# Delta-rule scan: key norms summed on TensorE, one copy moved to VectorE, preparation steps moved by one block

## The chip, the cores and the metric

The kernel runs on one core of one Trainium2 chip. The time is what the device takes for one execution of the whole program, in microseconds (us). Each engine of the core (TensorE, VectorE, ScalarE, GpSimd, SyncE) runs its own list of instructions in order; they wait for each other through semaphores. In the profile the engines are PE (PEld is TensorE's loading of stationary operands), DVE, ACT, POOL and SP.

## The reference, cut to what matters

The input is 8 sequences of 1024 tokens, 256 wide, with 16 heads of 16. Before the scan stand two layer norms and a projection to q, k, v and beta; behind it an output projection, a residual and a mixture of 64 experts. Those stages are untouched. The scan is

```
k = k / max(norm(k), 1e-6)              # per token and head, over 16 elements
S = zeros(b, NH, 16, 16)
for each token t:
    retrieval = S_t @ k_t
    S = S + outer(beta_t * (v_t - retrieval), k_t)
    o_t = S @ q_t
```

The 8 x 16 = 128 pairs of sequence and head are the 128 partitions; each holds its own 16 x 16 state S.

## The kernel before, in words

**Tiling.** `scan` walks the 1024 tokens in 16 windows of 64 tokens; a window is 16 blocks of 4 tokens, so there are 256 blocks. In a block the four updates are taken together: a small triangular system `X` (4 x 4 for each element of beta, made from the products of the keys with each other) turns the four differences `v - S k` into the four vectors `U` that are added to the state. The state itself lies in PSUM as two halves `S[0]` and `S[1]`. Windows 0, 1, 14 and 15 (and some others, by engine) are written out; the middle ones run in a loop of two windows per turn: for VectorE and GpSimd windows 2 to 13, for TensorE and ScalarE windows 2 to 11.

**A block on VectorE** (`window` in the vector section): `retrieve(0)` multiplies half 0 of S by the four keys (L967), `reduce(0)` sums over j, with -v as a 17th element (L979), `retrieve(1)`, `apply_x(0)` (L987), `reduce(1)`, `sum_x(0)` (L996), `expand(0)` (the outer product of U and k, L1001), and the last three for half 1. `free(0)`, `free(1)` and `free(2)` are places where one piece of the next window's preparation may stand: behind `retrieve(0)`, ahead of `expand(0)`, and behind `expand(1)`.

**The same block on the others.** TensorE's `update(n)` adds the four outer products of each half to S by multiplying with the identity (L647); it waits for `expand` (semaphores outer0, outer1) and for ScalarE's copy of the old state (Sc_ready). VectorE's next `retrieve(0)` waits for `update` (S_ready). ScalarE copies U out of PSUM (`copy_u`, L505) when a block's `expand(1)` is done, and then the state before the update (`copy_state`, L556). GpSimd multiplies U (`in_block`, L852) and the state (L870) with q for the outputs, which TensorE sums in `outputs` (L654), half a pair of blocks behind each `update`. TensorE also projects later windows (`project`, L701) and turns x in odd blocks 5 to 11 (`turn_x`, L690).

**The preparation of window w+1 during window w**, by block number:

| step | engine, line | block before | block now |
|---|---|---|---|
| sigmoid of beta, squares of k (`begin`) | ScalarE L491, L493 | 2 | 2 |
| sum of squares over 16 elements | VectorE L897, now TensorE | 3 | 3 |
| square root (`norms`) | ScalarE L498 | 3 | 4 |
| maximum, reciprocal, k times it (`normalize`) | VectorE L903, L906, L909 | 4 | 5 |
| products of keys, of queries and keys (`pairs`) | GpSimd L794 | 4 to 8 | 5 to 9 |
| their sums G over j (`sum_g`) | TensorE L712 | 6, 7, 8 | 7, 8, 9 |
| copies of beta and of G (`copy_g`) | ScalarE L538, L541 | 8 | 9 |
| sums H over j (`sum_h`) | TensorE L721 | 9 to 13 | 10 to 14 |
| 12 steps that solve for X (`solve`) | GpSimd L813 to L843 | 9 to 15 | 10 to 15 |

The steps of a block stand at its end in each engine's list. What TensorE does for block b behind `update(b)` therefore runs while VectorE is in block b+1, and so does most of GpSimd's work. The table is written by hand, as these numbers:

```
SQUARES = 3
NORMS = 3
NORMALIZE = 4
PAIRS_AT = 4
G_AT, G_PARTS = 6, 3
H_AT, H_PARTS = 9, 5
G_COPY = 8
SOLVE = 9
SOLVE_GROUPS = ((0,), (1, 2), (3, 4), (5, 6), (7, 8), (9,), (10, 11))
```

X is read first by `apply_x(0)` of block 0 of the next window, which waits for the last solve step (x_ready).

Of the kernel before, what the change touches and what calls it, by code (L numbers as in the profile page):

```python
# [319 lines left out]
def scan(nc, m, w, x, lanes_dram, scan_dram):  # L320

    with ExitStack() as c:
# [32 lines left out]
        ss, inv = sb("ss", [P, WIN]), sb("inv", [P, WIN])  # L355
# [17 lines left out]
        Hp = GH[:, NB * PAIRS:NB * (PAIRS + QPAIRS)].rearrange("p (n c) -> p n c", c=QPAIRS)  # L373
        tp = O[:, P:3 * P].rearrange("p (k b t) -> p k b t", k=KC, b=2)
# [21 lines left out]
        NORMS = 3  # L396
        NORMALIZE = 4
        PAIRS_AT = 4
        PAIR_GROUPS = ((0,), (1, 2), (3,), (4,), (5, 6))
        G_AT, G_PARTS = 6, 3  # L400
        H_AT, H_PARTS = 9, 5
# [5 lines left out]
        G_COPY = 8  # L407
        SOLVE = 9
        SOLVE_GROUPS = ((0,), (1, 2), (3, 4), (5, 6), (7, 8), (9,), (10, 11))
# [76 lines left out]
        def _(act):  # L486
# [8 lines left out]
            def norms(w):  # L495

                act.wait_ge(ss_ready, w + 2)
                act.activation(inv[:], ss[:], ACT.Sqrt).then_inc(norm_ready, 1)  # L498

            def copy_u(n, i):  # L500

                act.wait_ge(outer_ready[1], n + 2)
                if later(n, R):
                    act.wait_ge(o_in_ready, n - R + 2)
                act.copy(U[:, i % R], Up[i % 2]).then_inc(uc_ready, 1)  # L505
# [73 lines left out]
            def window(w, s, p, last=False, normalizes=True, turns=True, projects=True, goes_on=True):  # L579
                for i in range(NB):  # L580
                    n = w * NB + i
                    if i > 0 or later(n, 1):
                        copy_u(n - 1, (i - 1) % NB)
# [50 lines left out]
            copy_u(BLOCKS - 1, NB - 1)  # L634
# [5 lines left out]
        def _(pe):  # L640
# [64 lines left out]

            def sum_g(w, lo, hi):
# [18 lines left out]
            def window(w, s, p, last=False, turns=True, projects=True, goes_on=True):  # L725
                for b in range(NB):
# [17 lines left out]
                    if not last:  # L744
                        if 0 <= b - G_AT < G_PARTS:
                            sum_g(w + 1, (b - G_AT) * HD // G_PARTS, (b - G_AT + 1) * HD // G_PARTS)
# [11 lines left out]
            for k in range(AHEAD):  # L758
                project(0, 0, k)
            sum_g(0, 0, HD)  # L760
# [133 lines left out]
        def _(v):  # L894
            def squares(w):
                v.wait_ge(sq_ready, w + 2)
                v.tensor_reduce(ss[:], sq[:], AX.X, ALU.add).then_inc(ss_ready, 1)  # L897

# [13 lines left out]
            def prepare(w, s, b, k):  # L912

                if b == SQUARES and k == 2:
                    squares(w)
# [35 lines left out]
            def window(w, s, last=False, first=False):  # L951
                for b in range(NB):
# [19 lines left out]
                    def reduce(h, at):  # L972

                        v.wait_ge(step[h], at)
                        if h == 0:
                            v.wait_ge(v_ready, n + 2)
                            if later(n, 2):
                                v.wait_ge(uc_ready, n)
# [25 lines left out]

                    at = n * STEPS
                    retrieve(0)
                    free(0)
# [16 lines left out]
            squares(0)  # L1024
# [8 lines left out]
            window(NWIN - 1, 1, last=True)  # L1033

# [756 lines left out]
```

## Time and profile before

| | |
|---|---|
| median of 3 runs | 2271.07 us (2269.92 to 2274.01) |
| the profiled execution's own time | 2268.18 us |
| its span, first to last instruction | 2266.5 us |
| mean granted TensorE clock | 0.938 |
| VectorE busy | 1700.7 us (75%) |
| TensorE busy | 1825.7 us (81%), loading 1442.3 us (64%) |
| GpSimd busy | 1309.1 us (58%) |
| ScalarE busy | 850.6 us (38%) |

The scan fills the span from about 80 us (the first `retrieve`) to about 1520 us. Busy shares over the whole span mix it with the stages around it, so the scan is read block by block: a block is the time from one `retrieve(0)` to the next. A TensorE multiplication of 32-bit numbers shows as two records; a record of TensorE overlaps the next one, so its cost in a row of them is the distance from start to start and not its length.

### The profile page before, as it was taken

The numbers are of one execution on the slowest core, as the hardware profiler recorded it, in microseconds if no ns is written. First come the engines' busy times: TensorE is split into PE (matmuls) and PEld (weight loads), VectorE is DVE, ScalarE is ACT, GpSimd is POOL, SyncE is SP. The second block draws the span as 40 slices with busy tenths as digits, with TensorE's granted clock in tenths as the row PEclk, the third lists the DMA queues.
The fourth block names the chain that finished last, engine by engine and source line by source line (L and its number), as shares of the span: only waits on it lengthen the run. The fifth ranks groups of instructions, "written<-read, shape, count | busy, mean of one in ns | idle before, by whom it ended". The sixth has DMA issues, their size and how long they took to land. (4 is left out here: it accounts for less than half of the span.)

```text
span 2266.5 us, 39629 instructions
## 1 busy us (share of the span) xinstructions
PE 1825.7 (81%) x11264; PEld 1442.3 (64%) x11264; DVE 1700.7 (75%) x4155; ACT 850.6 (38%) x2348; POOL 1309.1 (58%) x1013
## 2 busy tenths in 40 slices
PE   6488988988989889888888887764688886777775
PEld 3376776767767767677677676654555553666564
DVE  6699999889988988989989999983544454545542
ACT  2245444444444544544544433225133331222221
POOL 0277877868868768678777787747000000455554
PEclk9699999999999999999999999997889998888988
DMA  8212212122122122121311220007352223577773
GB/s 231 94 29 84 66 38 85 30 67 79 34 77 75 38 67 56 57 66 31 94 57 38 66 66 10 10 8 228 94 139 79 75 79 84 146 170 175 182 171 73
DMA packets 280790, 189.69 MB, mean 84 GB/s; under 512 B 177696, under 2 KB 272032, under 8 KB 278560
## 3 DMA queue, kind: packets, MB, share of 16 engines
q1 hardware_dynamic: 261040, 161.28, 24.6%
q0 software_dynamic: 12288, 18.88, 4.9%
q10 hardware_dynamic: 7280, 7.34, 1.0%
q8 instruction: 85, 1.39, 0.2%
q14 instruction: 97, 0.79, 0.1%
HBM read 116.92 MB, written 70.55 MB: 83 GB/s over the span
## 5 line engine op out<-in xcount | busy, mean ns | idle before, releaser
L647 PE MATMUL sc_S<-sc_outer,ident 128*128 128x128 f32 x4096 | 592.3, 292 | 208.4 <-DVE sc_outer L1001 172.5
L647 PEld LDWEIGHTS sc_S<-sc_outer,ident 128*128 128x128 f32 x4096 | 510.7, 197 | 354.3 <-issue 181.3
L870 POOL TENSOR_TENSOR sc_sqp<-sc_Sc,sc_lanes 128x1024 f32<-128x1024 f32 x256 | 519.4, 2029 | 140.2 <-ACT sc_Sc L556 137.1
L979 DVE TENSOR_REDUCE sc_DU<-sc_prod 128x32 f32<-128x544 f32 x512 | 370.5, 724 | 40.8 <-DVE sc_prod L967 37.1
L967 DVE TENSOR_TENSOR sc_prod<-sc_S,sc_lanes 128x512 f32<-128x512 f32 x512 | 351.0, 686 | 53.1 <-PE sc_S L647 31.6
L1001 DVE TENSOR_TENSOR sc_outer<-sc_DU,sc_lanes 128x512 f32<-128x512 f32 x512 | 352.8, 689 | 17.1
L556 ACT COPY sc_Sc<-sc_S 128x128 f32<-128x128 f32 x512 | 191.8, 387 | 388.9 <-DVE sc_prod L967 388.6
L852 POOL TENSOR_TENSOR sc_uq<-sc_U,sc_KQ 128x256 f32<-128x256 f32 x256 | 196.8, 769 | 174.7 <-ACT sc_U L505 174.7
L654 PE MATMUL sc_OT<-ident,sc_sqp 128*128 128x128 f32 x2048 | 272.4, 277 | 0.0
L654 PEld LDWEIGHTS sc_OT<-ident,sc_sqp 128*128 128x128 f32 x2048 | 239.9, 145 | 0.0
L701 PE MATMUL sc_pj<-pj_W,pj_nT 128*128 128x512 f32 x448 | 236.6, 610 | 0.7 <-ACT sc_pj L526 0.7
L1564 POOL DMA_INDIRECT out_dram<-ex_yw,ex_tok_cur x64 | 101.8, 1590 | 145.5 <-DVE ex_tok_cur L1728 66.0
L505 ACT COPY sc_U<-sc_DU 128x64 f32<-128x64 f32 x256 | 54.2, 212 | 305.2 <-DVE sc_outer L1001 303.8
L1587 POOL MEMSET ex_zero<- 128x1 f32 x1 | 0.1, 98 | 287.2 <-POOLq L57 287.2
L996 DVE TENSOR_REDUCE sc_DU<-sc_xprod 128x32 f32<-128x128 f32 x512 | 147.8, 289 | 8.8
L1625 PE MATMUL ex_gu<-ex_xT,wgu 128*96 128x128 f32 x1024 | 149.7, 308 | 1.1 <-ACT ex_xT L1671 0.6
L987 DVE TENSOR_TENSOR sc_xprod<-sc_X,sc_DU 128x128 f32<-128x128 f32 x512 | 141.6, 277 | 4.5 <-POOL sc_X L843 4.4
L1625 PEld LDWEIGHTS ex_gu<-ex_xT,wgu 128*96 128x96 f32 x1024 | 135.9, 188 | 6.9 <-issue 1.7
L721 PEld LDWEIGHTS sc_GH<-sc_hprod,ident 128*128 128x128 f32 x512 | 77.3, 190 | 34.1 <-issue 34.1
L794 POOL TENSOR_TENSOR sc_hprod<-sc_lanes 128x1024 f32<-128x1024 f32 (+1 forms) x64 | 98.5, 1554 | 0.0
L1093 PE MATMUL ao_ps<-ao_w_out_sb,ao_oT 128*128 128x256 f32 x256 | 62.1, 404 | 34.4 <-DMA ao_oT<-scan_dram 33.1
L1612 PE MATMUL ex_tp<-ident,ex_xg 128*128 128x128 f32 x128 | 29.8, 318 | 74.0 <-DMA ex_xg<-rows_dram,ex_tok_cur 73.9
(187 smaller groups left out, 2826.4 us busy)
## 6 DMA issues: line engine op xcount, KB each, us to landing
sc_lanes<-lanes_dram SPq DMA_DIRECT2D x16, 2048.0 KB, 8.0
lanes_dram<-sc_stage SPq DMA_DIRECT2D x112, 256.0 KB, 4.1
wgu<-in_L_ffn_w_gate_dram SPq DMA_DIRECT2D x64, 192.0 KB, 3.1
wgu<-in_L_ffn_w_up_dram SPq DMA_DIRECT2D x64, 192.0 KB, 3.6
wd<-in_L_ffn_w_down_dram SPq DMA_DIRECT2D x64, 192.0 KB, 3.7
rows_dram<-rt_rows SPq DMA_DIRECT2D x16, 640.0 KB, 3.3
scan_dram<-sc_ow SPq DMA_DIRECT2D x16, 512.0 KB, 4.2
x_again<-in_L_attn_x_dram SPq DMA_DIRECT2D x8, 1024.0 KB, 12.1
```

Source lines behind the costliest of these rows:

```text
L556: act.copy(Sc[:, i % RS, :, h * HI:(h + 1) * HI].rearrange("p j i -> p i j"), S[h][:, 0:HI * HD].rearrange("p (i j) -> p i j", j=HD)).then ...
L647: last = pe.matmul(S[h][:, 0:HI * HD].rearrange("p (i j) -> p i j", j=HD), m["ident"][:], outer[:, h, :, t, :], start=False, stop=t == MB ...
L654: return pe.matmul(OT[:, 0:P], piece.rearrange("p r t -> p (r t)"), m["ident"][:], start=start, stop=stop, is_transpose=True)
L701: last = pe.matmul(pj[:], nT[:, u, k, 2 * g:2 * g + 2, :].rearrange("p b t -> p (b t)"), by_head(W[:, k], half), start=False, stop=k == 1, ...
L852: pool.tensor_tensor(uq[:, g, :, r].rearrange("p s (t i) -> p s t i", i=HD), U[:, b % R].rearrange("p i (s o) -> p s o i", o=1) .broadcast ...
L870: pool.tensor_tensor(sqp[:, g, :, r].rearrange("p j (t i) -> p j t i", i=HD), Sc[:, b % RS].rearrange("p j (o i) -> p j o i", o=1) .broadc ...
L967: v.tensor_tensor(prod[:, b % 2, half[h], :, 0:HD], S[h][:, 0:HI * HD].rearrange("p (i o j) -> p i o j", o=1, j=HD) .broadcast_to([P, HI, ...
L979: v.tensor_reduce(diff[b % 2][:, h], prod[:, b % 2, half[h]], AX.X, ALU.add, negate=True).then_inc(step[h], 1)
L987: v.tensor_tensor(xprod[:, h], X[:, s, b, half[h], :].rearrange("p i (a b) -> p i a b", b=MB), diff[b % 2][:, h].rearrange("p i (o b) -> p ...
L996: v.tensor_reduce(Up[b % 2][:, half[h], :], xprod[:, h], AX.X, ALU.add).then_inc(u_ready, 1)
L1001: v.tensor_tensor(outer[:, h], Up[b % 2][:, half[h], :].rearrange("p i (t o) -> p i t o", o=1) .broadcast_to([P, HI, MB, HD]), key, ALU.mu ...
L1625: last = pe.matmul(gu[d][0:FH, g * 2 + f, :], WGU[:, r, g, k, f * FH:(f + 1) * FH], xT[:, d, k, :], start=k == 0, stop=k == KC - 1)
```

## The change: what it does

- VectorE's sum of the squares (L897) goes. TensorE sums them with 16 multiplications by the identity, 64 columns each, behind everything else of block 3.
- The square root, the normalization, the products, the sums G and H and the start of the solve move one block later. The solve's 12 steps are packed in six groups in place of seven.
- ScalarE's `copy_u` goes. VectorE copies U of block n-1 behind `retrieve(0)` of block n, ahead of `reduce(0)`; `reduce(0)` loses its wait for that copy.

Line numbers of the changed kernel differ from those of the profile: `retrieve` is L963, `reduce` L973, the copy L1003, `update` L638, `outputs` L645, `project` L692, the sum of squares L702.

```
-        ss, inv = sb("ss", [P, WIN]), sb("inv", [P, WIN])
+        inv = sb("inv", [P, WIN])
...
+        ss = GH[:, NB * (PAIRS + QPAIRS):NB * (PAIRS + QPAIRS) + WIN]
...
         SQUARES = 3
-        NORMS = 3
-        NORMALIZE = 4
-        PAIRS_AT = 4
+        NORMS = 4
+        NORMALIZE = 5
+        PAIRS_AT = 5
...
-        G_AT, G_PARTS = 6, 3
-        H_AT, H_PARTS = 9, 5
+        G_AT, G_PARTS = 7, 3
+        H_AT, H_PARTS = 10, 5
...
-        G_COPY = 8
-        SOLVE = 9
-        SOLVE_GROUPS = ((0,), (1, 2), (3, 4), (5, 6), (7, 8), (9,), (10, 11))
+        G_COPY = 9
+        SOLVE = 10
+        SOLVE_GROUPS = ((0,), (1, 2), (3, 4), (5, 6, 7), (8, 9), (10, 11))
...
-            def copy_u(n, i):
-
-                act.wait_ge(outer_ready[1], n + 2)
-                if later(n, R):
-                    act.wait_ge(o_in_ready, n - R + 2)
-                act.copy(U[:, i % R], Up[i % 2]).then_inc(uc_ready, 1)
...
+            def sum_squares(w):
+
+                pe.wait_ge(sq_ready, w + 2)
+                pe.wait_ge(KQ_ready, w * MB + 1)
+                for j in range(HD):
+                    last = pe.matmul(ss, m["ident"][:], sq[:, :, j], start=j == 0, stop=j == HD - 1)
+                last.then_inc(ss_ready, 1)
...
                     if not last:
+                        if b == SQUARES:
+                            sum_squares(w + 1)
...
-                v.tensor_reduce(ss[:], sq[:], AX.X, ALU.add).then_inc(ss_ready, 1)
...
                         if h == 0:
                             v.wait_ge(v_ready, n + 2)
-                            if later(n, 2):
-                                v.wait_ge(uc_ready, n)
...
+                    def copy_u(n, b):
+
+                        if later(n, R):
+                            v.wait_ge(o_in_ready, n - R + 2)
+                        v.tensor_copy(U[:, b % R], Up[b % 2]).then_inc(uc_ready, 1)
+
                     at = n * STEPS
                     retrieve(0)
+                    if b > 0 or later(n, 1):
+                        copy_u(n - 1, (b - 1) % NB)
                     free(0)
```

On VectorE, the start of an ordinary block in the loop (S_ready: the state is updated; step0: `retrieve(0)` is done; uc_ready: U is copied; v_ready: -v is in place), before:

```order
L966 ISA
L967 TENSOR_TENSOR sc_prod<-sc_S,sc_lanes 128x32x16 [waits sc_S_ready]
L974 ISA
L976 REGISTER_ALU [waits sc_step0]
L979 TENSOR_REDUCE sc_DU<-sc_prod 128x32 [waits sc_uc_ready,sc_v_ready]
L966 REGISTER_ALU
```

and in the changed kernel:

```order
L962 ISA
L963 TENSOR_TENSOR sc_prod<-sc_S,sc_lanes 128x32x16 [waits sc_S_ready]
L1002 REGISTER_ALU
L1003 COPY sc_U<-sc_DU 128x64 [waits sc_o_in_ready]
L970 ISA
L972 REGISTER_ALU [waits sc_step0]
L973 TENSOR_REDUCE sc_DU<-sc_prod 128x32 [waits sc_v_ready]
```

The copy stands between the product and its sum, and the sum waits for two semaphores in place of three.

On TensorE in the loop, from the outputs of block 3 to the update of block 4 in the changed kernel:

```order
L645 MATMUL sc_OT<-ident,sc_sqp 128x128 x5
L645 MATMUL sc_OT<-ident,sc_uq 128x128 x4
L692 MATMUL sc_pj<-pj_W,pj_nT 128x512
L699 REGISTER_ALU
L700 ISA [waits sc_sq_ready]
L702 MATMUL sc_GH<-sc_sq,ident 128x64 [waits sc_KQ_ready]
L702 MATMUL sc_GH<-sc_sq,ident 128x64 x15
L635 REGISTER_ALU
L636 ISA [waits sc_outer0]
L638 MATMUL sc_S<-sc_outer,ident 128x128 [waits sc_Sc_ready]
```

Before, the update's rows followed the projection's (L692 here, L701 before) directly; the 16 multiplications L702 are new between them.

On GpSimd, the solve's last steps in blocks 13 to 15 with the outputs' work between them (each L852 and L870 begins a block), before:

```order
L829 TENSOR_TENSOR sc_T<-sc_N,sc_X 128x256 [waits sc_solved]
L832 TENSOR_TENSOR sc_N<-sc_N,sc_T 128x256 [waits sc_solved]
L852 TENSOR_TENSOR sc_uq<-sc_U,sc_KQ 128x4x64 [waits sc_uc_ready]
L870 TENSOR_TENSOR sc_sqp<-sc_Sc,sc_lanes 128x16x64 [waits sc_Sc_ready]
L835 TENSOR_TENSOR sc_T<-sc_X 128x256 [waits sc_solved]
L838 TENSOR_TENSOR sc_X<-sc_N,sc_T 128x256 [waits sc_solved]
L852 TENSOR_TENSOR sc_uq<-sc_U,sc_KQ 128x4x64 [waits sc_uc_ready]
L870 TENSOR_TENSOR sc_sqp<-sc_Sc,sc_lanes 128x16x64 [waits sc_o_ready,sc_Sc_ready]
L843 TENSOR_TENSOR sc_X<-sc_X,sc_beta 128x256x3 [waits sc_solved]
```

and in the changed kernel (L854 and L872 are the outputs' work there):

```order
L831 TENSOR_TENSOR sc_T<-sc_N,sc_X 128x256 [waits sc_solved]
L834 TENSOR_TENSOR sc_N<-sc_N,sc_T 128x256 [waits sc_solved]
L837 TENSOR_TENSOR sc_T<-sc_X 128x256 [waits sc_solved]
L854 TENSOR_TENSOR sc_uq<-sc_U,sc_KQ 128x4x64 [waits sc_uc_ready]
L872 TENSOR_TENSOR sc_sqp<-sc_Sc,sc_lanes 128x16x64 [waits sc_o_ready,sc_Sc_ready]
L840 TENSOR_TENSOR sc_X<-sc_N,sc_T 128x256 [waits sc_solved]
L845 TENSOR_TENSOR sc_X<-sc_X,sc_beta 128x256x3 [waits sc_solved]
```

The same 12 steps stand in the same order, but the first three of these rows now belong to block 13 and not to blocks 12 and 13, and the whole solve begins one block later and ends in the same block 15.

## Rows read from the trace of the kernel before

**Rows 1.** Busy time by stretch: us; PE, PEld, DVE, ACT, POOL; PEclk; DMA; GB/s.
```profile
577.68:582.96 5.28, 4.84 (x32) 3.60 (x32) 4.90 (x10) 2.67 (x9) 4.61 (x5) 1.00 0.00 0
559.66:565.90 6.24, 5.28 (x37) 4.28 (x38) 5.94 (x11) 6.21 (x11) 2.66 (x2) 1.00 0.05 13
565.90:572.41 6.51, 4.26 (x28) 3.26 (x27) 6.37 (x14) 4.01 (x12) 2.88 (x3) 0.95 0.65 152
209.91:216.65 6.74, 4.27 (x30) 3.25 (x29) 6.35 (x14) 4.28 (x12) 3.26 (x3) 1.00 0.66 156
588.27:594.03 5.76, 5.74 (x44) 5.03 (x45) 4.91 (x10) 3.06 (x10) 4.91 (x4) 1.00 0.01 3
594.03:600.21 6.18, 5.42 (x43) 4.78 (x42) 4.91 (x10) 3.34 (x9) 2.46 (x4) 1.00 0.00 0
626.81:634.42 7.61, 6.65 (x48) 5.64 (x49) 4.90 (x10) 1.51 (x6) 7.39 (x5) 1.00 0.48 113
639.70:645.55 5.85, 5.79 (x30) 5.22 (x31) 5.00 (x10) 1.49 (x6) 2.79 (x2) 0.71 0.01 3
221.69:226.73 5.04, 4.85 (x32) 3.60 (x32) 4.90 (x11) 2.47 (x8) 4.83 (x5) 1.00 0.00 0
```

**Rows 2.** VectorE in order of time, looped blocks 6 and 4: start, us, instruction, idle before.
```profile
578.57 0.73 DVE L979 TENSOR_REDUCE sc_DU<-sc_prod 128x32 f32<-128x544 f32 x1 [0.19 <-DVE sc_prod L967]
...
566.52 0.20 DVE L903 TENSOR_SCALAR sc_inv<-sc_inv 128x64 f32<-128x64 f32 x1
566.78 0.73 DVE L979 TENSOR_REDUCE sc_DU<-sc_prod 128x32 f32<-128x544 f32 x1
```

**Rows 3.** VectorE in order of time, a written-out block, number 6 of window 1.
```profile
222.41 0.73 DVE L979 TENSOR_REDUCE sc_DU<-sc_prod 128x32 f32<-128x544 f32 x1
```

**Rows 4.** TensorE in order of time, blocks 8 and 9 of a looped window.
```profile
589.28 0.82 PE L654 MATMUL sc_OT<-ident,sc_sqp 128*128 128x128 f32 x6
...
590.47 0.46 PE L690 MATMUL sc_O<-ident,pj_xw 64*128 64x64 f32 x4
590.86 1.13 PE L701 MATMUL sc_pj<-pj_W,pj_nT 128*128 128x512 f32 x2
591.82 1.25 PE L712 MATMUL sc_GH<-sc_gprod,ident 128*128 128x96 f32 x10
592.91 1.98 PE L647 MATMUL sc_S<-sc_outer,ident 128*128 128x128 f32 x16
...
594.83 1.25 PE L654 MATMUL sc_OT<-ident,sc_sqp 128*128 128x128 f32 x10
...
596.78 1.48 PE L712 MATMUL sc_GH<-sc_gprod,ident 128*128 128x96 f32 x12
```

**Rows 5.** ScalarE in order of time, the end of block 9 of that window.
```profile
598.44 0.21 ACT L505 COPY sc_U<-sc_DU 128x64 f32<-128x64 f32 x1
598.58 0.61 ACT L556 COPY sc_Sc<-sc_S 128x128 f32<-128x128 f32 x2
```

**Rows 6.** GpSimd in order of time, from block 9 to that window's end.
```profile
599.45 2.03 POOL L870 TENSOR_TENSOR sc_sqp<-sc_Sc,sc_lanes 128x1024 f32<-128x1024 f32 x1
...
603.13 0.77 POOL L852 TENSOR_TENSOR sc_uq<-sc_U,sc_KQ 128x256 f32<-128x256 f32 x1
...
624.31 2.03 POOL L870 TENSOR_TENSOR sc_sqp<-sc_Sc,sc_lanes 128x1024 f32<-128x1024 f32 x1 [0.76 <-ACT sc_Sc L556]
...
631.48 3.04 POOL L843 TENSOR_TENSOR sc_X<-sc_X,sc_beta 128x512 f32<-128x512 f32 x2
```

**Rows 7.** VectorE in order of time, block 0 of window 7, which begins at 723.24.
```profile
725.73 0.29 DVE L987 TENSOR_TENSOR sc_xprod<-sc_X,sc_DU 128x128 f32<-128x128 f32 x1 [0.29 <-POOL sc_X L843]
```

**Rows 8.** TensorE and VectorE in order of time, ahead of the first window.
```profile
76.05 1.22 DVE L897 TENSOR_REDUCE sc_ss<-sc_sq 128x64 f32<-128x1024 f32 x1 [5.23 <-ACT sc_sq L618]
...
83.60 7.09 PE L712 MATMUL sc_GH<-sc_gprod,ident 128*128 128x96 f32 x32 [8.34 <-POOL sc_gprod L794]
```

**Rows 9.** TensorE in order of time, block 0 of window 6.
```profile
638.51 3.07 PE L647 MATMUL sc_S<-sc_outer,ident 128*128 128x128 f32 x16 [3.27 <-DVE sc_outer L1001]
```

More of the change, by code:

```diff
@@ L497, in norms @@
                 act.wait_ge(ss_ready, w + 2)
-                act.activation(inv[:], ss[:], ACT.Sqrt).then_inc(norm_ready, 1)
-            def copy_u(n, i):
-                act.wait_ge(outer_ready[1], n + 2)
-                if later(n, R):
-                    act.wait_ge(o_in_ready, n - R + 2)
-                act.copy(U[:, i % R], Up[i % 2]).then_inc(uc_ready, 1)
+                act.activation(inv[:], ss, ACT.Sqrt).then_inc(norm_ready, 1)
             def normalize_x(c, j):
@@ L581, in window @@
                     n = w * NB + i
-                    if i > 0 or later(n, 1):
-                        copy_u(n - 1, (i - 1) % NB)
                     copy_state(n, i)
@@ L633, in _ @@
             window(NWIN - 1, 1, NWIN // 2 - 1, last=True, normalizes=False, turns=False, projects=False)
-            copy_u(BLOCKS - 1, NB - 1)
             for i in range(NO - 2, NO):
@@ L759, in _ @@
                 project(0, 0, k)
+            sum_squares(0)
             sum_g(0, 0, HD)
@@ L894, in _ @@
         def _(v):
-            def squares(w):
-                v.wait_ge(sq_ready, w + 2)
-                v.tensor_reduce(ss[:], sq[:], AX.X, ALU.add).then_inc(ss_ready, 1)
             def normalize(w, s, k):
@@ L912, in prepare @@
             def prepare(w, s, b, k):
-                if b == SQUARES and k == 2:
-                    squares(w)
                 if b == NORMALIZE:
@@ L1023, in _ @@
                 v.memset(X[..., a * MB + a + 1:(a + 1) * MB], 0.0).then_inc(x_ready, 1)
-            squares(0)
             for k in range(3):
@@ L1033, in _ @@
             window(NWIN - 1, 1, last=True)
+            v.wait_ge(u_ready, BLOCKS * 2 + 1)
+            v.tensor_copy(U[:, (BLOCKS - 1) % R], Up[(BLOCKS - 1) % 2]).then_inc(uc_ready, 1)
 def attn_out(nc, m, x, scan_dram, w_out, b_out):
```

## The prediction, on record before the changed kernel ran

> **What bounds the kernel now.** I read the busy shares of the page first: VectorE and TensorE are both near nine tenths through the scan, so that stage decides, and shares do not tell which of the two. The busy time by stretch, cut at each `retrieve(0)`, does [rows 1]. An ordinary looped block takes 5.28 us and VectorE is busy for 4.90 of it; the rest is the loop's own hand-overs: `retrieve(0)` to `reduce(0)`, and TensorE's update to the next `retrieve(0)`. I then went through the instructions of each engine in order of time in two of these blocks. The blocks that are longer are the ones with a step of the preparation or a wait: block 3 with the squares 6.24, block 4 with the normalization 6.51, block 8 at 5.76, block 9 at 6.18, and each second block 15, where the loop turns back, 7.61. VectorE's chain of small steps is the bound, and each other engine counts where it makes this chain wait. So each edit is priced by what it does to the length of a block; no DMA and no queue of SyncE is moved.
>
> **The change part by part.** I call "late" what a block gains over 5.28 us.
>
> *The squares leave VectorE.* Block 3 falls from 6.24 to 5.28 [rows 1]: 0.96 saved in each of the 15 windows that prepare another, 14.4 us.
>
> *The squares come to TensorE.* In block 8, `outputs` begins 1.01 us after the block (589.28 against 588.27), since the second half of the update stands ahead of it [rows 1, 4]. Outputs and projection take 1.95 (594.83 to 596.78) [rows 4]. So the new sums begin 2.96 into block 4. Each multiplication is two passes. No row has a 32-bit pass against the identity with 64 columns; with 96 columns ten passes take 1.09 (591.82 to 592.91), 0.109 each, and the outputs' ten with 128 columns at most 1.19 (589.28 to 590.47) [rows 4]. So the length of a pass hardly follows its columns there, and 0.109 is the upper end. From below, a pass could go by its columns: the projection's two of 512 take 0.96 (590.86 to 591.82) [rows 4], 0.94 ns a column, so 0.060. I take 0.109: 32 passes, 3.49 us, end 6.45 into the block. The update's first half then needs 1.12 until the next `retrieve(0)` (592.91 to 594.03) [rows 1, 4]. Block 4 becomes 7.57, late by 2.29; in its ordinary form TensorE has 5.28 - 1.12 - 2.96 = 1.20 us free there. This is 32.1 us in windows 0 to 13. Window 14 projects nothing (1.95 less ten passes of 0.109, 0.86 us less), and in the written-out windows the ordinary block is 5.04 and not 5.28 [rows 1], which adds 2.2 together: 34.3 us.
>
> *The normalization moves from block 4 to block 5*, with the same three instructions, 1.23 in either block. In the written-out windows and wherever ScalarE's root came late it costs more before: 6.74 - 5.04 = 1.70 in block 4 of window 1 [rows 1]. Now the sums end over a microsecond ahead of block 5, so this goes: 0.45 in about 5 windows, 2.2 saved.
>
> *G moves to blocks 7, 8 and 9.* ScalarE stops in `copy_g` until TensorE has the last third, and the copy of the state, hence the update, comes late: block 9 is late by 0.90 [rows 1]. Now that third ends 596.78 + 1.48 - 594.03 = 4.23 into its block. Moved to an odd block it has the transposes of x in front of it, and the update ahead no longer ends early: as in block 8, outputs begin at 1.01, and with transposes and projection they take 2.54 (589.28 to 591.82) [rows 4]; with the third's 1.48 that is 5.03, 0.80 later. ScalarE's copy of U, 0.14 in its queue (598.44 to 598.58) [rows 5], no longer stands ahead of the state's copy. Net 0.66 in 13 windows that turn x: 8.6 us. ScalarE's pieces that queue behind that wait (outputs, projections, x) have until the block after and stay covered.
>
> *The solve is moved, its end is not.* Before, GpSimd goes from the end of block 9's product (599.45 + 2.03 = 601.48) to the end of the last step (631.48 + 3.04 = 634.52) [rows 6], with one idle stretch of 0.76. In a window without a turn of the loop X comes 0.29 late for block 0 [rows 7]. Now the chain begins one block later, 5.28, has one outputs pair fewer in it (2.03 + 0.77 = 2.80) and no room for the idle 0.76: X comes 1.72 later, 2.01 late in all. Where the loop turns back, block 15 is 2.33 longer [rows 1] and hides it. Ten of the 15 passages from window to window have no such turn: 17.2 us. In these TensorE then idles some 2.5 us in block 0. Before the block of rows 1 in which the granted clock was 0.71 (between the two levels 1.2 and 2.4 GHz) it had idled 3.27 [rows 9], and that block took 5.85, 0.57 more than ordinary. I count 0.4 for ten blocks: 4 us.
>
> *The copy of U on VectorE.* It stands where VectorE waits 0.19 for its own product [rows 2]. Block 4 shows what a 64-element instruction costs there: with L903 in that place `reduce(0)` begins at 566.78 - 565.90 = 0.88, without it at 578.57 - 577.68 = 0.89 [rows 1, 2]. So 0, against 0.20 (L903's own time) for 255 copies, 51 us, if nothing covered it. Queued behind it is `reduce(0)` alone; its own wait is for an output eight blocks back. GpSimd gets U about 0.9 into the block and not at its start, and needs it only for work that ends ahead of its product's start in the middle of the block.
>
> The Trainium skill (Perfetto Trace Analysis, Optimizing Scalar/DVE Operations) puts VectorE's access overhead at about 125 ns from PSUM and 60 ns from SBUF, and L903 reads SBUF. By that estimate the copy's 64 elements would hold VectorE for some 0.19, until about 0.81; a looped block would not feel it, 64 written-out ones would feel 0.09 each, and the forecast would be 6 us higher. No row here has so small a read from PSUM on VectorE.
>
> *One wait fewer.* In the loop `reduce(0)` begins 0.89 after `retrieve(0)`, in a written-out block 0.72 (222.41 - 221.69) [rows 1 to 3]. The loop's waits take instructions of their own, two behind step0, and one goes: I take half of the 0.17, 0.08, between 0 and 0.17. Blocks whose length TensorE, ScalarE or the turn sets gain nothing (4, 8, 10, 11, 12, 15): 10 blocks in 12 looped windows, 9.6 saved.
>
> *Ahead of the first window* TensorE runs its first 32 passes for G in 7.09, and the squares take VectorE 1.22 [rows 8]: 5.9 us more.
>
> **Sum:** -14.4 + 34.3 - 2.2 + 8.6 + 17.2 + 4 - 9.6 + 5.9 = +43.8 us. The profiled execution took 2268.18, so 2312.0; it lies 2.9 below the median of the runs, so against them 2314.9. I say 2315.
>
> **The rivals.**
>
> *The sums fit in TensorE's gap* (not slower). Place: block 4. If a pass takes 1.20 / 32 = 0.038 or less, block 4 is not late, and the start costs nearly nothing: 43.8 - 34.3 - 5.9 = +3.6, 2275, no change. For it: only 64 columns move. Against it: by columns alone a pass would still be 0.060, and from 128 columns to 96 hardly anything was saved, as if the load of the identity set the pace. The Trainium skill (TensorE: Matmul & The Clock Gate, Back-to-back issue gap) gives about 25 ns for 1 to 64 columns, as an isolated gap; its price would be this rival's.
>
> *X is not later.* If GpSimd makes up the block, because its steps close up further than I see, the 21.2 us of the solve and its idle TensorE go: 2294. For it: it idles at several places before. Against: my reckoning has already used the one idle stretch inside the chain that is over half a microsecond.
>
> *Reading single elements is slow.* The sums read every 16th element, 64 bytes apart; all moving operands of these rows have runs of 16 or more. At twice 0.94 ns a column a pass is 0.12 and hardly longer than 0.109; at four times it is 0.24, block 4 is 4.2 later again, and 14.5 such blocks give 61 us: 2376. [...]
>
> *Both of the first two* give 2254, faster; the point is a late X under 1.2 us with sums that fit.
>
> **How the numbers follow.** Forecast 0.69, X not later 0.12, slow reads 0.05, sums that fit 0.07, both 0.07. The forecast's own range is 2292 to 2334, by 0.060 for a pass (23 us less), 0 to 0.17 for the wait (10 either way), a copy that costs 0.1 in the written-out blocks (6) and the idle clock (4). To hold 8 in 10 it is taken down to 2287, for X not later; above, 2336. This measurement can tell 0.2%, some 4.5 us, from no change. Faster 0.07, same 0.07, slower 0.86.
>
> **What would show it.** Right: 16 multiplications of 64 columns in block 4 with 0.109 from pass to pass, `retrieve(0)` of block 5 waiting about 2.3 for TensorE; block 3 at 5.2, block 10 near 6.8 and block 9 ordinary; `apply_x(0)` of block 0 waiting about 2 for GpSimd in every window that follows no turn of the loop; `reduce(0)` at 0.81 after `retrieve(0)` in the loop. Wrong: passes of half that length, a copy that pushes `reduce(0)` past 0.9, or no wait for X. A copy of 0.2 a block would make me too low by up to 50.

## The result: 2326 us against 2273, slower by 2.5%

The changed kernel takes 2326.18 us (median of 4, 2323.66 to 2334.33); the kernel before, run beside it, 2272.54 (2269.92 to 2276.43). The ratio is 1.0247, 95% interval 1.0229 to 1.0264. Forecast were 2315 us, a range of 2287 to 2336, and 0.86 for slower. The time lies 11 us above the forecast.

The profiled execution of the changed kernel was its slowest, 2334.33; its span is 2332.6, 66.1 longer than before. From the first `retrieve(0)` to the last, the blocks grew by 53.4, the start ahead of them by 7.0 (79.67 to 86.69); the other 5.6 lie behind the scan in code that the change leaves alone, and the second execution that was profiled (below) doesn't show them. So 60.5 us are to be explained, where the sum had 43.8.

**Busy time by stretch, changed kernel** (columns as in [rows 1]): window 5, in this order block 3, block 4, block 5, block 9, block 10, then block 0 of windows 7 and 3.

```profile
590.48:595.68 5.20, 4.37 (x29) 3.36 (x29) 5.03 (x11) 5.19 (x9) 1.94 (x2) 1.00 0.00 0
595.68:603.35 7.67, 7.61 (x62) 7.14 (x63) 5.02 (x11) 4.74 (x11) 3.66 (x3) 1.00 0.59 139
603.35:609.82 6.47, 4.99 (x37) 3.99 (x36) 6.40 (x15) 2.01 (x6) 2.80 (x2) 1.00 0.00 1
626.01:631.22 5.21, 5.16 (x39) 4.33 (x37) 5.03 (x12) 3.05 (x6) 4.08 (x4) 1.00 0.00 0
631.22:638.09 6.87, 6.20 (x46) 5.33 (x47) 5.03 (x12) 1.74 (x7) 2.97 (x4) 1.00 0.01 2
...
758.57:766.05 7.48, 4.24 (x28) 3.23 (x28) 5.12 (x12) 2.59 (x10) 6.89 (x5) 1.00 0.90 338
382.51:391.05 8.54, 5.19 (x30) 4.37 (x31) 5.12 (x12) 2.59 (x10) 7.03 (x5) 0.81 0.82 309
```

Against [rows 1] block 3 fell from 6.24 to 5.20 and block 9 from 6.18 to 5.21; block 4 rose from 6.51 to 7.67, with TensorE busy for 7.61 of it, and block 10 to 6.87. Block 5 now carries the normalization. The two blocks 0 have the same work on every engine, and the second is 1.06 longer with the granted clock at 0.81: 0.14 of that is X, the rest lies behind `apply_x(0)`.

**TensorE in order of time, changed kernel, block 4 of window 5** (start, us, instruction; columns as in [rows 4]):

```profile
597.83 1.02 PE L692 MATMUL sc_pj<-pj_W,pj_nT 128*128 128x512 f32 x2
598.68 3.71 PE L702 MATMUL sc_GH<-sc_sq,ident 128*128 128x64 f32 x32
602.22 1.98 PE L638 MATMUL sc_S<-sc_outer,ident 128*128 128x128 f32 x16
```

The new sums begin 3.00 into the block (598.68 against 595.68) and the update 3.54 later: 32 passes of 0.111 with 64 columns, as long as those with 96 in [rows 4].

**VectorE in order of time, changed kernel:** block 0 of window 7, which follows no turn of the loop, then block 0 of window 4, which follows one.

```profile
758.57 0.69 DVE L963 TENSOR_TENSOR sc_prod<-sc_S,sc_lanes 128x512 f32<-128x512 f32 x1 [0.15 <-PE sc_S L638]
759.18 0.21 DVE L1003 COPY sc_U<-sc_DU 128x64 f32<-128x64 f32 x1
759.39 0.73 DVE L973 TENSOR_REDUCE sc_DU<-sc_prod 128x32 f32<-128x544 f32 x1
...
762.88 0.29 DVE L981 TENSOR_TENSOR sc_xprod<-sc_X,sc_DU 128x128 f32<-128x128 f32 x1 [2.18 <-POOL sc_X L845]
...
478.27 0.69 DVE L963 TENSOR_TENSOR sc_prod<-sc_S,sc_lanes 128x512 f32<-128x512 f32 x1 [2.49 <-issue]
...
479.73 0.68 DVE L963 TENSOR_TENSOR sc_prod<-sc_S,sc_lanes 128x512 f32<-128x512 f32 x1
482.57 0.29 DVE L981 TENSOR_TENSOR sc_xprod<-sc_X,sc_DU 128x128 f32<-128x128 f32 x1 [2.16 <-issue]
```

In window 7 `apply_x(0)` begins 4.31 into the block (2.49 before, [rows 7]) and waits 2.18 for X. `reduce(0)` begins 0.82 after `retrieve(0)` where it was 0.89 [rows 2], with the copy in front of it. In window 4 GpSimd's last step of X ends 1.87 into the block, and yet `apply_x(0)` begins at 4.30: the profile finds nothing that it waits for ("issue"). No step of the prediction has that.

**What VectorE waited for in the scan:** kernel before, then changed kernel (instruction and releaser: us in total, times, longest).

```profile
DVE sc_DU L979 <- DVE sc_prod L967: 37.1, 180, 0.5
DVE sc_prod L967 <- PE sc_S L647: 31.6, 53, 1.4
DVE sc_prod L967 <- issue: 12.1, 5, 2.5
...
DVE sc_xprod L987 <- POOL sc_X L843: 4.4, 10, 1.0
...
DVE sc_prod L963 <- PE sc_S L638: 92.1, 92, 2.6
DVE sc_xprod L981 <- POOL sc_X L845: 24.6, 10, 3.5
DVE sc_prod L963 <- issue: 12.1, 5, 2.5
...
DVE sc_xprod L981 <- issue: 3.2, 3, 2.2
DVE sc_DU L973 <- issue: 2.1, 6, 0.4
```

TensorE's `update` is waited for 60 us longer, X 20 us longer. The 180 short waits of `reduce(0)` for VectorE's own product (L979 for L967) are gone: the copy now stands there. The five waits of 2.5 are the loop's turns, in both kernels; the last two rows are new.

### The profile page after: what moved, and what is told of

The parts are those of the page before. It is cut to its first block and busy times, and to the rows that moved or that the text cites. A ratio compares the mean times of both kernels' runs of the same rounds, so it can differ in the third digit from the quotient of the medians.

```text
span 2332.6 us, 40147 instructions
## 1 busy us (share of the span) xinstructions
PE 1888.2 (81%) x11776; PEld 1510.2 (65%) x11776; DVE 1708.6 (73%) x4395; ACT 802.9 (34%) x2092; POOL 1310.7 (56%) x1013
## 3 DMA queue, kind: packets, MB, share of 16 engines
q8 instruction: 87, 1.43, 0.2%
## 5 line engine op out<-in xcount | busy, mean ns | idle before, releaser
L638 PE MATMUL sc_S<-sc_outer,ident 128*128 128x128 f32 x4096 | 589.2, 292 | 205.1 <-DVE sc_outer L995 173.6
L638 PEld LDWEIGHTS sc_S<-sc_outer,ident 128*128 128x128 f32 x4096 | 513.6, 198 | 335.9 <-issue 174.0
L872 POOL TENSOR_TENSOR sc_sqp<-sc_Sc,sc_lanes 128x1024 f32<-128x1024 f32 x256 | 519.6, 2030 | 189.1 <-ACT sc_Sc L550 188.9
L963 DVE TENSOR_TENSOR sc_prod<-sc_S,sc_lanes 128x512 f32<-128x512 f32 x512 | 351.2, 686 | 111.9 <-PE sc_S L638 92.1
L973 DVE TENSOR_REDUCE sc_DU<-sc_prod 128x32 f32<-128x544 f32 x512 | 370.0, 723 | 2.9 <-issue 2.1
L854 POOL TENSOR_TENSOR sc_uq<-sc_U,sc_KQ 128x256 f32<-128x256 f32 x256 | 197.1, 770 | 175.2 <-DVE sc_U L1003 174.2
L645 PE MATMUL sc_OT<-ident,sc_sqp 128*128 128x128 f32 x2048 | 272.4, 277 | 0.0
L645 PEld LDWEIGHTS sc_OT<-ident,sc_sqp 128*128 128x128 f32 x2048 | 239.2, 144 | 0.3
L692 PE MATMUL sc_pj<-pj_W,pj_nT 128*128 128x512 f32 x448 | 234.7, 606 | 0.7 <-ACT sc_pj L520 0.7
L1315 PE MATMUL rt_gu<-rt_shared_dn,rt_act_in 96*128 96x256 f32 x256 | 77.5, 470 | 21.1 <-DVE rt_act_in L1458 21.1
```

Source lines behind the costliest of these rows:

```text
L638: last = pe.matmul(S[h][:, 0:HI * HD].rearrange("p (i j) -> p i j", j=HD), m["ident"][:], outer[:, h, :, t, :], start=False, stop=t == MB ...
L645: return pe.matmul(OT[:, 0:P], piece.rearrange("p r t -> p (r t)"), m["ident"][:], start=start, stop=stop, is_transpose=True)
L692: last = pe.matmul(pj[:], nT[:, u, k, 2 * g:2 * g + 2, :].rearrange("p b t -> p (b t)"), by_head(W[:, k], half), start=False, stop=k == 1, ...
L854: pool.tensor_tensor(uq[:, g, :, r].rearrange("p s (t i) -> p s t i", i=HD), U[:, b % R].rearrange("p i (s o) -> p s o i", o=1) .broadcast ...
L872: pool.tensor_tensor(sqp[:, g, :, r].rearrange("p j (t i) -> p j t i", i=HD), Sc[:, b % RS].rearrange("p j (o i) -> p j o i", o=1) .broadc ...
L963: v.tensor_tensor(prod[:, b % 2, half[h], :, 0:HD], S[h][:, 0:HI * HD].rearrange("p (i o j) -> p i o j", o=1, j=HD) .broadcast_to([P, HI, ...
```

## The experiments

A time is the median, a ratio is to the kernel before on the same chip. The sums alone, the moved steps alone and the copy alone ran on a chip on which the changed kernel itself came to 1.0284 (2335.56 us).

### The sums on TensorE alone

```
before.py with sum_squares, and no squares on VectorE:
- SQUARES = 3
+ SQUARES = 2        # TensorE; NORMS = 3 and all that follows stay
```

> The kernel before with the sums of squares on TensorE alone; norms, normalization and all that follows stay in the blocks of before, so the sums stand one block earlier than in the changed kernel, and U stays with ScalarE. Theory (32 passes of 0.1115, in order ahead of the next update): ScalarE's squares end 3.5 into block 3, so the sums begin there and block 3 becomes 3.5 + 3.6 + 1.12 = 8.2 against 6.24 (+2.0 in 15 windows, 30 us); the late norms go (-2), the start costs 7: about 35 us slower, 2307. X stays at 2.5 in block 0 (straight passages), so blocks 0 and 9 don't move. Rival (the sums' cost comes from the moved steps behind them, not from TensorE's queue): no slower than 2280.

Measured: 2299.0 us, ratio 1.0124 (1.0093 to 1.0155). TensorE in block 3 of window 5, which begins at 575.01:

```profile
578.54 3.81 PE L712 MATMUL sc_GH<-sc_sq,ident 128*128 128x64 f32 x32 [0.26 <-ACT sc_sq L494]
```

The sums wait for ScalarE's squares and begin at 3.53; block 3 takes 8.29, 2.05 more than before, and nearly all other blocks stay. The trace has the expected 30 us there; the start cost 4.4 and not 7, and the whole came out 8 below what was expected. TensorE's sums cost by themselves, without the moved steps.

### Five of the sixteen sums

```
-                for j in range(HD):
+                for j in range(5):
...
-                act.activation(inv[:], ss, ACT.Sqrt).then_inc(norm_ready, 1)
+                act.activation(inv[:], ss, ACT.Sqrt, scale=64.0).then_inc(norm_ready, 1)
```

> The changed kernel with 5 of the 16 planes of squares summed (the other 11 are left out, and the norms are taken 8 times as long, so that the keys stay short). Theory (block 4 is late by what TensorE's passes take in order ahead of the update, beyond the 1.2 us it has free): 10 passes of 0.1115 end 4.1 into block 4, which becomes 5.25 against 7.66; at the start 22 passes of 0.22 fewer: 34 + 4.8 us faster than the changed kernel, 2288 to 2297, ratio to before about 1.009. Rival (block 4 waits for something else that came with the moved steps, the norms or ScalarE): block 4 stays over 7, ratio 1.024.

Measured: 2304.61 us, ratio 1.0137 (1.0111 to 1.0163). Blocks 4 and 5 of window 5 by stretch:

```profile
578.54:583.75 5.21, 5.12 (x38) 4.45 (x38) 5.03 (x12) 3.00 (x8) 3.41 (x3) 1.00 0.78 184
583.75:591.37 7.62, 5.38 (x33) 4.37 (x34) 6.58 (x15) 3.62 (x9) 2.78 (x2) 0.91 0.05 13
```

Block 4 is ordinary again, 2.46 shorter in 14 windows: 34 us of it are TensorE's queue. But 8 us came back in block 5, 1.15 longer in each odd window from 1 to 11, where VectorE now waits for ScalarE's root (six waits of some 0.97 beside the 8.2 ahead of the scan):

```profile
DVE sc_inv L901 <- ACT sc_inv L499: 14.0, 7, 8.2
```

In the changed kernel the long block 4 hides that wait. So the whole came out 8 us or more short of the expectation, for a wait that appears once its cover is gone.

### The moved steps alone

```
before.py with NORMS 4, NORMALIZE 5, PAIRS_AT 5, G_AT 7, H_AT 10, G_COPY 9, SOLVE 10
- SOLVE_GROUPS = ((0,), (1, 2), (3, 4), (5, 6), (7, 8), (9,), (10, 11))
+ SOLVE_GROUPS = ((0,), (1, 2), (3, 4), (5, 6, 7), (8, 9), (10, 11))
```

> The kernel before with the moved steps alone: norms at 4, normalization and pairs at 5, G at 7 to 9, its copy at 9, the solve at 10 in six groups; squares stay on VectorE, U on ScalarE. Theory: X ends 4.3 into block 0 in the straight passages (2.5 before), block 0 about 7.5 there and 8.5 where TensorE's clock has fallen, 25 to 29 us with block 1; G's last third in an odd block 8 us; late norms gone -2: 31 to 36 us slower, about 2305. Rival (X's wait in the changed kernel comes from GpSimd getting U later, from VectorE's copy, and not from the solve's place): 2280 to 2285, X as before.

Measured: 2320.2 us, ratio 1.0203 (1.0169 to 1.0236), 47 us by the medians where 31 to 36 were expected. VectorE's waits in the scan:

```profile
DVE sc_prod L967 <- PE sc_S L647: 55.4, 70, 2.0
...
DVE sc_xprod L987 <- POOL sc_X L843: 23.7, 10, 3.4
...
DVE sc_inv L903 <- ACT sc_inv L498: 3.3, 6, 0.7
```

X is waited for as in the changed kernel, with neither VectorE's copy nor the sums: the rival that put X's wait on the copy falls. Blocks 0 and 1 gave 27 us. More than expected came from blocks 9 and 10 (13, with ScalarE still copying U) and from blocks 4 and 5 (6, where the late root stays late without a long block 4 ahead of it).

### A shorter solve

```
+                        ns = slice(0, 1) if lag == 2 else slice(0, NB)
-                        pool.tensor_tensor(lag_of(X[:, s], lag), lag_of(X[:, s], lag), early(lag), ALU.mult
+                        pool.tensor_tensor(lag_of(X[:, s, ns], lag), lag_of(X[:, s, ns], lag),
+                                           beta[:, s, ns, :, 0:MB - lag], ALU.mult
```

> The changed kernel with GpSimd's next to last step of the solve (3.07 us) cut to one sixteenth of its blocks; the rest of that step is left out, and the last step follows it as before. Theory (block 0 of the straight passages waits for X, and TensorE's idle time there brings the fallen clock): X ends 1.5 into block 0, apply_x(0) begins at 2.05 to 2.1 and block 0 falls to 5.5 to 5.8 in windows 1, 2, 3, 5, 7, 9, 11, 13, 14, 15, where it is 7.4 to 9.5: 25 to 28 us faster than the changed kernel, ratio to before about 1.013 to 1.016. Rival (block 0 is late from something else as well, a fetch of instructions or the clock without the wait): 15 us or less.

Measured: 2307.6 us, ratio 1.0153 (1.0128 to 1.0177). VectorE in block 0 of window 7, which begins at 745.98:

```profile
748.75 0.29 DVE L983 TENSOR_TENSOR sc_xprod<-sc_X,sc_DU 128x128 f32<-128x128 f32 x1 [0.64 <-POOL sc_X L846]
```

The 3.07 of the expectation are two steps that the profile shows as one row; cutting one brought X 1.54 earlier (2.74 against 4.28) and not 2.8. Block 0 there fell by as much, 7.48 to 5.94. So the block follows X one to one; over the ten straight passages it is 19 us, where 25 to 28 were expected. Windows 8 and 10, behind a turn of the loop, got 1.5 and 3.5 longer, though X was there 0.5 into the block or earlier: the "issue" wait again.

### VectorE's copy alone, and the changed kernel a second time

```
before.py with copy_u on VectorE; in reduce(0):
-                            if later(n, 2):
-                                v.wait_ge(uc_ready, n)
```

> The kernel before with one part of the change alone: VectorE copies U, behind retrieve(0) of the next block, and reduce(0) loses its wait for the copy. Theory (the copy lies in VectorE's own wait, and what is gained is one register-valued wait): reduce(0) at 0.82 after retrieve(0) in the loop (0.89 before) and at 0.74 in the written-out windows (0.73 before); about 8 blocks in each of 12 looped windows are 0.07 shorter, 6.7 us, and block 9 loses ScalarE's 0.14 in 15 windows, 2 us: faster by 6 to 9 us, about 2264. Rival 1 (the copy holds VectorE for its 0.21): 51 us slower. Rival 2 (TensorE or ScalarE sets the pace of an ordinary block, so that a shorter step on VectorE is worth nothing): no change.

> The changed kernel once more, for a second trace: 2323 to 2329. Theory A (VectorE's late apply_x(0) of 2.2 and 0.9 us in block 0 of windows 4 and 6, where X is there in time, is an instruction fetch that comes and goes between executions): other windows, or none, show it, and the sum of the blocks 0 differs by some us. Theory B (it belongs to the changed program): the same windows show it with the same size.

Measured: the copy alone 2277.13 us, ratio 1.0028 (1.0010 to 1.0046), slower where 6 to 9 us were to be gained; the changed kernel again 2335.56, 1.0284 (1.0252 to 1.0316). VectorE's waits, copy alone and then the changed kernel's second trace:

```profile
DVE sc_prod L957 <- issue: 30.0, 10, 3.7
...
DVE sc_xprod L981 <- issue: 5.6, 5, 2.0
DVE sc_DU L973 <- issue: 2.1, 6, 0.4
```

With the copy alone every ordinary looped block is 0.07 shorter, as expected, and block 0 of windows 4, 6, 8, 10 and 12 is 3.3 to 4.2 longer. VectorE in block 0 of window 6:

```profile
636.89 0.69 DVE L957 TENSOR_TENSOR sc_prod<-sc_S,sc_lanes 128x512 f32<-128x512 f32 x1 [2.48 <-issue]
637.50 0.22 DVE L997 COPY sc_U<-sc_DU 128x64 f32<-128x64 f32 x1
637.71 0.73 DVE L967 TENSOR_REDUCE sc_DU<-sc_prod 128x32 f32<-128x544 f32 x1
641.68 0.69 DVE L957 TENSOR_TENSOR sc_prod<-sc_S,sc_lanes 128x512 f32<-128x512 f32 x1 [3.25 <-issue]
```

After each turn of the loop VectorE stands still a second time. The changed kernel does so too, in both traces behind `retrieve(1)`, for as long as the late X does not hide it. The place belongs to the program, as in theory B of its expectation, but not the size: 2.2 and 0.9 us in windows 4 and 6 of the first trace, 1.4, 1.1, 0.9 and 2.0 in windows 4, 6, 8 and 10 of the second. Counting VectorE's traced instructions from the program's start, those of its sequencer too, the first `retrieve(0)` of the loop is number 569 with the copy alone and 566 in the changed kernel, and the first instruction that comes late is 6 and 9 behind it: number 575 both times. In the kernel before the loop's first `retrieve(0)` is 538. Where the stall lies, a transfer of instructions runs:

```profile
q14 instruction: 1, 0.01, 0.9%
```

That is queue 14 between 639.5 and 641.6, one piece of 8 KB (columns: packets, MB, share), which starts at 639.8. A piece also starts 3.0 to 3.7 into these blocks in the copy alone with empty instructions (below), where VectorE doesn't stand still, and the trace doesn't say whose pieces queue 14 carries; that VectorE waits for this one is inferred from its time. So the next theory: VectorE's instructions come in pieces, and a piece whose first instruction is 575 comes late when the turn of the loop lands just ahead of it.

### The stream of instructions moved

```
+            for _ in range(16):
+                v.nop().then_inc(passed, 1)
             with v.Fori(1, NWIN // 2 - 1) as p:
```

in the changed kernel, in the one with the copy alone, and (31 of them) in the kernel before.

> The changed kernel with 16 empty instructions (each one update of a semaphore that nobody waits for) in VectorE's program ahead of its loop. Theory (instruction stream): in the changed kernel and in the one with VectorE's copy alone VectorE stands still at the same place of its stream, 9 instructions behind the first retrieve(0) of a turn of the loop in the one, 6 in the other, which is the 575th instruction from the start in both; an 8 KB fetch of instructions starts 0.4 to 3.0 us into block 0 and VectorE goes on 1.7 us after it. The 16 instructions put that place ahead of the loop, so apply_x(0) of block 0 begins at 2.0 to 2.1 in windows 4, 6, 8, 10 and 12 (3.56, 3.20, 3.06, 4.14 and 2.35 in the second trace of the changed kernel): 5 to 8 us faster than the changed kernel, ratio to before about 1.023 where the changed kernel has 1.025 to 1.028. Rival (the work behind the loop's turn, X or TensorE, holds these blocks): apply_x(0) there as before, no difference.

> VectorE's copy of U alone, with the same 16 empty instructions ahead of VectorE's loop. Theory (instruction stream): the stall of 3.9 to 4.3 us behind reduce(0) of block 0 in windows 4, 6, 8, 10 and 12 goes, block 0 falls from 9.5 to 9.9 there to 5.3 to 6.2, 18 us; what is left is the wait that reduce(0) lost, 0.07 a block: 2260 to 2265, ratio 0.9945 to 0.998. Rival 1 (the copy itself makes block 0 wait after a turn): ratio 1.003 as without the instructions. Rival 2 (the instructions move the stall to another block of the loop, at the same price): ratio 1.003, and another block shows 4 us.

> The kernel before, with nothing of the change in it, and 31 empty instructions in VectorE's program ahead of its loop, so that the first retrieve(0) of the loop stands at the place of the stream (569) that it has in the kernel with VectorE's copy alone. Theory (where VectorE's stream stands against the pieces in which its instructions are fetched decides whether a turn of the loop stalls twice): VectorE stands still some six instructions behind the first retrieve(0) of each turn, ahead of the 575th instruction, and block 0 of windows 4, 6, 8, 10 and 12 grows from 5.3 to 6.4 to 9 to 10: 15 to 20 us slower, ratio 1.006 to 1.009. Rival (the second stall needs the copy on VectorE or ScalarE's shorter program, in which fewer pieces are fetched at the turn): no difference to before, 0.999 to 1.001.

Measured: the changed kernel 2321.5 us, 1.0219 (1.0199 to 1.0239); the copy alone 2255.95, 0.993 (0.9913 to 0.9947); the kernel before 2292.15, 1.0089 (1.0065 to 1.0112). VectorE in block 0 of window 6, the copy alone with the 16, then the kernel before with the 31:

```profile
633.62 0.69 DVE L957 TENSOR_TENSOR sc_prod<-sc_S,sc_lanes 128x512 f32<-128x512 f32 x1 [2.51 <-issue]
...
635.08 0.68 DVE L957 TENSOR_TENSOR sc_prod<-sc_S,sc_lanes 128x512 f32<-128x512 f32 x1
...
643.26 0.69 DVE L967 TENSOR_TENSOR sc_prod<-sc_S,sc_lanes 128x512 f32<-128x512 f32 x1 [2.61 <-issue]
...
648.53 0.69 DVE L967 TENSOR_TENSOR sc_prod<-sc_S,sc_lanes 128x512 f32<-128x512 f32 x1 [3.66 <-issue]
```

VectorE's waits in the changed kernel with the 16, and in the kernel before with the 31:

```profile
DVE sc_xprod L981 <- POOL sc_X L845: 23.1, 10, 3.2
DVE sc_prod L963 <- issue: 12.3, 5, 2.7
...
DVE sc_prod L967 <- issue: 32.4, 11, 3.7
```

All three went the theory's way, and its rivals fall; the second gained 4 us more than its expectation allowed. In the first the wait at `apply_x(0)` for "issue" is gone (it begins at 2.05 behind each turn), and so are the six of 0.4 at `reduce(0)` of block 7. The second gains 0.7% and is faster than both kernels; its scan is 11.6 shorter than before, 5.5 of it by 0.07 in each of seven blocks of a looped window, 2.0 in block 9, 2.5 in block 4 and 1.7 in block 0. The third computes what the kernel before computes, with the same work on every engine, and lost 20 us: block 0 behind a turn takes 9.2 to 10.0, 18 us in five windows, and the late instruction is again number 575. Another 2.5 go once, in the block that holds the 31 instructions (7.55 for 5.04).

The Trainium skill (Runtime: NRT & Kernel Launch, Instruction fetch mechanics) says that fetching ahead is sequential and that a taken branch to a place outside the window in hand stalls until the target's page is there. The traces agree on the stall at each turn (2.5, five times) and show that it can come twice. What the page has as 16 KiB blocks holds here for queue 8 (87 pieces, 1.43 MB on the changed kernel's page); those of queue 14 are 8 KB (70, 0.57 MB). Why the second piece is asked for only 5.0 us after the first (634.8 and 639.8 with the copy alone), or 0.4 to 2.5 into the block in the changed kernel, is not settled here.

### The wait put back, and a second copy

```
copy alone with the 16 empty instructions, and
+                            if later(n, 2):
+                                v.wait_ge(uc_ready, n)
or
+                        v.tensor_copy(again[:], Up[b % 2])
                         v.tensor_copy(U[:, b % R], Up[b % 2]).then_inc(uc_ready, 1)
```

> VectorE's copy alone with the 16 empty instructions, and the wait of reduce(0) for the copy of two blocks before put back (it is always met). Theory (what the copy's move gains is one register-valued wait of VectorE's sequencer): reduce(0) again 0.89 after retrieve(0) in the loop, 0.07 longer in some 8 to 9 blocks of 12 windows: 7 us slower than without the wait (0.993), ratio 0.996 to 0.997. Rival (the gain comes from ScalarE, which no longer has the copy in its queue): 0.993, and reduce(0) at 0.82.

> VectorE's copy alone with the 16 empty instructions, and a second copy of the same 64 elements to a tile that nobody reads, in front of the first. Theory (one copy just fits in VectorE's wait ahead of reduce(0), there is no room for a second): the copies stand from 0.61 to about 0.95, reduce(0) at 0.87 to 0.95 in the loop and in the written-out windows (0.82 and 0.74 with one): 0.05 to 0.13 later in some 100 looped blocks and 0.13 to 0.21 in some 50 written-out ones, 12 to 24 us slower than with one copy (0.993): ratio 0.998 to 1.004. Rival (VectorE's copy costs nothing at any number, since TensorE sets the pace): 0.993. Rival (each copy costs its whole 0.21): 54 us, ratio 1.017.

Measured: with the wait 2270.25 us, 1.0000 (0.9984 to 1.0017); with two copies 2267.46, 1.0001 (0.9981 to 1.0021). VectorE in a looped block with the wait, then in a written-out block with two copies:

```profile
579.06 0.69 DVE L957 TENSOR_TENSOR sc_prod<-sc_S,sc_lanes 128x512 f32<-128x512 f32 x1
579.66 0.21 DVE L999 COPY sc_U<-sc_DU 128x64 f32<-128x64 f32 x1
579.94 0.73 DVE L969 TENSOR_REDUCE sc_DU<-sc_prod 128x32 f32<-128x544 f32 x1
...
201.70 0.69 DVE L958 TENSOR_TENSOR sc_prod<-sc_S,sc_lanes 128x512 f32<-128x512 f32 x1
202.30 0.21 DVE L998 COPY sc_again<-sc_DU 128x64 f32<-128x64 f32 x1
202.44 0.21 DVE L999 COPY sc_U<-sc_DU 128x64 f32<-128x64 f32 x1
202.57 0.72 DVE L968 TENSOR_REDUCE sc_DU<-sc_prod 128x32 f32<-128x544 f32 x1
```

A wait that is always met moves `reduce(0)` from 0.82 to 0.88 in the loop; in a written-out block it stays at 0.74. It takes the whole gain of the copy's move, 14 us, where 7 were expected. Of the 12.8 us by which the scan grew, some 7 are that 0.07; 2.1 are six late `reduce(0)` in block 10, 0.4 each as in block 7 of the changed kernel; the rest lies around the turns, in blocks 15, 0 and 1. ScalarE's relief shows in block 9 (6.04 for 6.18, 2.0 us in the scan), which those six take back.

Two copies put `reduce(0)` at 0.87, in the loop and outside it. One alone leaves it at 0.74 in a written-out block, 0.01 later than before: the first copy is almost free, and the second costs 0.13 there and 0.05 in the loop.

### A faster version

```
copy alone with the 16 empty instructions, and on ScalarE
+                    act.wait_ge(outer_ready[0], n + 1)
+                    put_v(...)                        # v of block n+1, ahead of the state's copy
                     copy_state(n, i)
+                    if i == G_COPY + 1 and not last:
+                        copy_g(w + 1, 1 - s)          # was at the end of block G_COPY
and in reduce(0) on VectorE
+                            if not later(n, 1):
                                 v.wait_ge(v_ready, n + 2)
```

> VectorE's copy alone with the 16 empty instructions, and two edits more on the kernel before: ScalarE writes v for block n+1 at the start of block n (behind a wait for VectorE's expand(0) of the block before), ahead of the state's copy, so that reduce(0) needs no wait for it; and ScalarE takes G over in block 9 behind the copy of the state instead of at the end of block 8. Theory: reduce(0) at 0.74 in the loop (0.82), 0.07 in 8 to 9 blocks of 12 windows, 7 us; block 9, late by 0.7 to 0.9 since ScalarE stood in copy_g ahead of the state's copy, becomes ordinary in 13 windows, 10 us; X as before, since GpSimd needs G only at 2.9 in block 9: 2236 to 2244, ratio 0.985 to 0.988. Rival (ScalarE, which now waits for VectorE at the start of each block, becomes late with the state's copy): TensorE's update later, 0.993 or more. Rival (X comes later with G): block 0 of the straight passages longer by what G is later, up to 1 us, 0.99.

Measured: 2237.52 us, ratio 0.9858 (0.9831 to 0.9885). Block 9 of window 5 by stretch:

```profile
585.62:590.80 5.18, 5.16 (x42) 4.49 (x40) 4.94 (x11) 3.42 (x8) 4.30 (x5) 1.00 0.00 0
```

It took 6.18 in the kernel before [rows 1]. Its ordinary looped blocks take 5.12 (5.28 before), and X ends 2.48 into block 0 as ever. Waiting for G ahead of the state's copy was what made block 9 late; with G copied later block 10 is 0.2 longer (5.42, where the copy alone with the 16 has 5.21). Both edits ran together, so their shares are read from the blocks and not measured apart.

## Why the forecast came out 11 us low, step by step

The sign and the place of each cost in the sum came out as forecast, and none of the rivals did. Two steps missed, TensorE's clock in its size and the turns of the loop altogether, and most other errors had the same sign. The margin is thin: on the second chip the changed kernel took 2335.56, at the upper end of the range.

- **Squares off VectorE, -14.4:** block 3 fell to 5.20, in all 15.5, of which 0.9 is the wait.
- **Squares on TensorE, +34.3, late norms, -2.2:** block 4 of 7.57 came out at 7.66, since a pass takes 0.111 and not 0.109 and the sums begin at 3.00 and not 2.96. Blocks 4 and 5 together grew by 33.3, forecast 32.1. Sums that fit in the gap and slow reads of single elements are both refuted by that pass; five sums of sixteen show that the passes are the cause.
- **G, +8.6:** block 10 of 6.84 came out at 6.87, block 9 ordinary; blocks 9 and 10 together +8.2.
- **X, +17.2:** the chain ends 1.8 later in most looped straight passages (1.72 forecast) and 2.0 to 2.3 later in windows 1, 14 and 15; `apply_x(0)` is later by 19.6 in ten.
- **TensorE's clock, +4:** mis-sized. TensorE stands idle for over 3 us in all ten (some 2.5 forecast), and in nine the granted clock was under 1.00, between the levels 1.2 and 2.4 GHz, in block 0 or in block 1. In six of them the update of block 0 itself is slowed by 0.8 to 0.9, in windows 11 and 5 by 0.5 and 0.15: from `apply_x(0)` to the next `retrieve(0)` it took 4.08 in window 3, after 3.35 idle, and 3.17 in window 7, after 3.20 idle, where the clock stayed at 1.00. With block 1, and without window 15, where the kernel before had it too, that is 7 us. The 0.4 a block came from [rows 9] and their 0.57; the block that has waited pays 0.9 when the fall comes in time for its own update, and when that is so the runs don't show.
- **No wait behind a turn of the loop:** this step failed, for a cause that was not in the sum. X is hidden there as forecast, but VectorE's instructions come late: 3.2 us at `apply_x(0)` and 2.1 in block 7 in the first trace, 5.6 and 2.1 in the second. I had priced the copy by the time it holds VectorE, and not by its place in the program: 31 copies stand in the written-out windows ahead of the loop and move its first `retrieve(0)` from number 538 to 569 (566 in the changed kernel). With these stalls moved away the ratio is 1.0219, 6 us less than in the first comparison (1.0247; the two intervals overlap) and 15 less than in the second (1.0284).
- **One wait fewer, -9.6:** 0.07 a block was right (0.08 taken), but block 7 and some others gained nothing: in all some 7 us. It is paid in the loop alone.
- **The copy at 0:** right, and the estimate from the Trainium skill (Perfetto Trace Analysis, Optimizing Scalar/DVE Operations) of 6 us more was not borne out, as a written-out block with one copy shows 0.01. Its 125 ns from PSUM are near the 0.13 that a second, uncovered copy costs; the 0.19 estimated from them with the elements added is not.
- **The start, +5.9:** 7.0 in the first trace, 4.7 in the second; the 32 passes took 5.46 there.

In sums: X 2.4 over, the clock 3, the instruction stream 4, the waits 2, blocks 4 and 5 and the start 2 to 3 make most of the 16.7 between 43.8 and 60.5 in the profiled scan; by the medians 10 of them count. The parts measured alone are 26 (sums), 47 (moved steps) and -15 (copy, without the stalls), by the medians; their 58 is 7 over the 51 of the changed kernel without stalls, which is about what the late root costs where no long block 4 hides it.

## What to carry to other kernels

A small, free instruction can still cost by its place: where an engine runs a loop, look in the waits for "issue" right behind the branch, and compare with a copy of the kernel whose loop stands some instructions later. Sums by identity on TensorE cost here by the pass, not by the column, from 64 to 128 columns (0.111, 0.109 and at most 0.12), so narrow operands are dear. A wait on a register's value cost VectorE 0.07 us in the loop even when it was met; order another engine's work so that a wait already there implies it.

## What was new about the hardware

- The kernel before, with 31 empty instructions ahead of VectorE's loop, is 0.9% slower: the turn of the loop then stalls VectorE for 2.6 to 2.7 and, six instructions on, for 2.9 to 3.7 us. The same place in the stream, number 575, stalls three different programs.
- Of ten stretches in which TensorE idled for X, nine show a lower granted clock behind the wait, but at different places: in six the update that ended the wait was slowed by 0.8 to 0.9, in two by 0.5 or less, in one only what followed was, in one nothing, with the same work.
- A second copy of 64 elements from PSUM costs 0.13 in a written-out block though its record is 0.21 long: the two copies, which don't depend on each other, overlap by 0.08.
